# Eight-core gated cross-attention with an int8 feed-forward: transposed maxima in a scores bank, keys and values two heads earlier, batch 1's q, v and x spread over the first slots, constant matmuls between them

## The chip, the cores and the metric

The kernel runs on the eight cores of one Trainium2 chip. Each core takes two of the sixteen batches and all weights; the cores exchange nothing. The metric is the device time of the slowest core in microseconds, the median over runs. The profile is of one execution, on the slowest of its cores (core 6).

## What is computed

For each batch (256 rows of 256 numbers, 16 heads of 16) the reference computes

```python
xn = (x - mean(x)) / sqrt(var(x) + 1e-5)
q, k, v = xn @ Wq.T + bq, ctx @ Wk.T + bk, ctx @ Wv.T + bv        # per head: 16 columns
scores = where(mask == 0, -1e9, (q @ k.T) / 4)
x = x + tanh(g_xattn) * (softmax(scores) @ v @ Wo.T + bo)
y = (x - mean(x)) / sqrt(var(x) + 1e-5)
y_int, rhs_int = round(y / (rowmax|y| / 127)), round(rhs / (colmax|rhs| / 127))
x = x + tanh(g_ffn) * (y_int @ rhs_int) * y_scale * rhs_scale
```

## The kernel before

Everything is written out by hand: five engine programs, each in its own fixed order, tied by semaphores. B = 2 batches of H = 16 heads give HEADS = 32 heads in a row, in GROUPS = 8 groups of G = 4. q and k are kept as a high and a low fp32r part, stacked by DMA (stack_q, stack_k on SyncE) over 64 partitions, so that one matmul of 64 rows computes a head's scores.

**The start.** TensorE projects k, q and v of batch 0 and k and v of batch 1, with constant matmuls (keep_warm) between. count_zeros and ScalarE's raise_flag tell whether the mask holds a zero; TensorE loads the flag (L926) and branches. Here no mask is zero.

**The slots.** slots() walks n = 0, 1, 2, ...; the programs of ScalarE and VectorE walk the same n. For each even n below 32, scores_by_query(n) (L730) writes the scores of heads n and n+1, queries on partitions, into two of the four s1 banks; VectorE's reduce_scores (L498) takes their negative row maxima. transpose_max(g) (L775) at slot 4g+4 turns a group's maxima into rows in the bank half mix[:, 1]; ScalarE's evacuate_max (L377) copies them to max_row. scores_by_key(n - LAG) (L754 adds the maxima, L759 the scores, keys on partitions) fills two of three s2 banks, and ScalarE's exp_head (L365) makes probs of each. values(g) (L788) at slot 4g + VALUES_AFTER multiplies four heads' probs with v_ones (v and a column of ones) into mix[:, 0]; evacuate_strip on ScalarE copies the result. LAG is 8 and VALUES_AFTER 14. In slot 1 project_q(1) projects q of batch 1; slot 3 has VectorE's quantise_rhs (L489 to L493, after rhs_in is loaded), slot 24 sum_rows, slot 31 transpose_rhs and spread_rhs_scale.

**GpSimd's order.** After neg_ident its program reads:

```python
            pool.wait_ge(sm["rhs_step"], 3)
...
            for b in range(B):
                pool.memset(va[b][:, :, :, R:STRIP], 1.0).then_inc(sm["ones_ready"], 1)
            pool.wait_ge(sm["ones_ready"], 1 + B)
```

The tile names of va are v_ones in the profile. After that come out_bias, wo_mean, wo_centred, xb and xc.

**The end.** PARTS divides the strips into five sets; transpose_strips(n) (L800), VectorE's normalise(n) (L506, L509), transpose_attn (L812), a bias add (evacuate_attn), project_out (L836) and VectorE's quantise(b) (L544 to L565) follow one another. STRIPS, ATTN_SLOT, OUT_SLOT, ATTN_LAST and Y_SLOT give the slots. Where one n has several steps, VectorE does normalise, evacuate_attn, quantise in that order. After the slots: project_out(1, 0), the last strips, ffn of batch 0 (L864), transpose_last (L817) and project_last (L843) for the last 8 heads of batch 1, 12 constant matmuls (L682), transpose_y (L854) and ffn of batch 1.

Of the kernel before, what the change touches and what calls it, by code (L numbers as in the profile page):

```python
# [30 lines left out]
LAG = 8  # L31
VALUES_AFTER = 14
# [9 lines left out]
def build(nc, x, ctx_t, mask, params, wq, wk, wv, wo, bo, rhs_t, out):  # L42
    with ExitStack() as stack:
# [96 lines left out]
        q_bank = [[s1[2][:, 0], s1[3][:, 0]], [s2[0][:, 0], s2[0][:, 1]]]  # L140
        x_bank, v_bank = [s2[0], s2[0]], [s2[1], mix]
        rhs_bank, spread_bank = s1[2], s1[3][:, 0]

        values_bank = [mix] * (GROUPS - 1) + [s2[1]]
        strip_bank = [s1[0], s1[1], s1[1], s1[1], s2[0]]
        attn_bank = {(0, 0): s1[2][:, 0], (0, 1): s1[2][:, 1], (1, 0): s1[2][:, 0]}
        last_bank = [s1[1][:, 0], s2[1][:, 0]]
        o_bank = [s1[3], s1[0]]
        y_bank = [[s2[2][:, 0], s2[2][:, 1]], [s2[0][:, 0], s2[2][:, 0]]]
        ffn_bank = [[s1[2][:, 0], s1[2][:, 1]], [mix[:, 0], s2[1][:, 0]]]  # L150
# [30 lines left out]

        SLOTS = HEADS - G + VALUES_AFTER + 2

# [46 lines left out]
        def _(sp):  # L230
# [16 lines left out]
            sp.dma_start(rhs_in[:], rows_of(rhs_t)).then_inc(sm["rhs_loaded"], 16)  # L247
            for f in range(2):
                stack_k(sp, 1, f, k_hi, "k_hi_ready", (0, 1))
                stack_k(sp, 1, f, k_lo, "k_lo_ready", (2, 3))  # L250
            for f in range(2):
                stack_q(sp, 1, f, HIGH, q_stacked[1][f])
                stack_q(sp, 1, f, LOW, q_stacked[1][f])
# [91 lines left out]
        def _(act):  # L345
# [21 lines left out]
            def evacuate_v(b):  # L367

                act.wait_ge(sm["v_projected"], b + 1)
# [3 lines left out]
            def evacuate_max(g):  # L373
# [3 lines left out]
                act.activation(max_row[g % 2][:], mix[:, 1], ACT.Copy).then_inc(sm["max_row_ready"], 1)  # L377
# [45 lines left out]
            evacuate_v(1)  # L423
            evacuate_x(1)
            for n in range(SLOTS):
                if 0 <= n - LAG < HEADS:
                    exp_head(n - LAG)
                for g in range(GROUPS):
                    if n == max_slot(g) + 1:
                        evacuate_max(g)  # L430
                    if n == values_slot(g) + 1:
                        evacuate_strip(g)
                if n == Q_SLOT:
                    for f in range(2):
                        high_q(1, f)
                if n == ATTN_LAST:
                    evacuate_attn()
            evacuate_y(0, 0)
            evacuate_y(0, 1)
            evacuate_last()  # L440
# [8 lines left out]
        def _(dve):  # L449
# [51 lines left out]
            def normalise(n):  # L501
# [6 lines left out]
                for t in range(T):  # L508
                    dve.tensor_tensor(attn[b][:, t, gs[0] * G * R:(gs[-1] + 1) * G * R].rearrange("p (h r) -> p h r", r=R),  # L509
                                      heads[:, t, :, 0:R], inv[:, t].unsqueeze(2).broadcast_to([P, G * len(gs), R]),  # L510
                                      ALU.mult).then_inc(sm["attn_ready"], 1)

# [134 lines left out]
        def _(pe):  # L647
# [14 lines left out]
            def project_q(b):  # L662
                if b == 0:
                    pe.wait_ge(sm["wq_loaded"], 16)
                pe.wait_ge(sm["xt_ready"], b + 1)
                for f in range(2):
# [3 lines left out]
            def project_v(b):  # L670
                if b == 0:
                    pe.wait_ge(sm["wv_loaded"], 16)
                for n in range(T * DH):
                    t, d = divmod(n, DH)
# [21 lines left out]
            def transpose_rhs():  # L696

                pe.wait_ge(sm["rhs_rounded"], DH)
                pe.wait_ge(sm["s1_reduced"], HEADS // 2)
# [16 lines left out]
            def scores_by_query(i, masked):  # L716
# [21 lines left out]
            def scores_by_key(i, masked):  # L738
# [4 lines left out]
                if i == 0:  # L743
                    pe.wait_ge(sm["pick_ready"], 2)
                    pe.wait_ge(sm["q_lo_ready"], 2 * B)
                    pe.wait_ge(sm["v_ready"], B)
                elif i == 2:
                    pe.wait_ge(sm["k_lo_ready"], 2 * B)
# [19 lines left out]
            def transpose_max(g):  # L768
                pe.wait_ge(sm["s1_reduced"], 2 * g + 2)
                if g == 0:  # L770
                    pe.wait_ge(sm["v_ready"], B)
                elif g >= 3:
                    pe.wait_ge(sm["strips_ready"], g - 2)
                for t in range(T):
                    last = pe.transpose(mix[:, 1, t * P:(t + 1) * P], neg_max[:, g, t], ident[:])  # L775
# [205 lines left out]
```

## Time and profile before

| what | us |
|---|---|
| median of 3 runs (lowest, highest) | 76.76 (76.26, 76.84) |
| the profiled execution | 76.95 |
| its span on core 6, the slowest | 75.2 |
| spans of the other cores | 71.0 to 74.0 |

The span runs from the first to the last instruction of a core. The granted clock is given as a share of TensorE's full 2.4 GHz; 0.50 is 1.2 GHz. A timeline row gives start, length (from the first start to the last end of the merged instructions), engine, line, operation, tiles and count, and in brackets the idle time before it with what ended it. Matmuls overlap, so the distance to the next row's start is often shorter than the length.

### The profile page before, as it was taken

The numbers are of one execution on the slowest core, as the hardware profiler recorded it, in microseconds if no ns is written. First come the engines' busy times: TensorE is split into PE (matmuls) and PEld (weight loads), VectorE is DVE, ScalarE is ACT, GpSimd is POOL, SyncE is SP. The second block draws the span as 40 slices with busy tenths as digits, with TensorE's granted clock in tenths as the row PEclk, the third lists the DMA queues.
The fourth block names the chain that finished last, engine by engine and source line by source line (L and its number), as shares of the span: only waits on it lengthen the run. The fifth ranks groups of instructions, "written<-read, shape, count | busy, mean of one in ns | idle before, by whom it ended". The sixth has DMA issues, their size and how long they took to land.

```text
span 75.2 us, 1394 instructions; the slowest of 8 cores (71.0 to 75.2 us)
## 1 busy us (share of the span) xinstructions
PE 62.1 (83%) x502; PEld 44.5 (59%) x502; DVE 44.1 (59%) x97; ACT 32.9 (44%) x73; POOL 25.9 (34%) x50
## 2 busy tenths in 40 slices
PE   5993799999861399899999999999999999986400
PEld 6992688787631177664566575758668564663100
DVE  0063079890629995905395769845744955379820
ACT  3310135434240206575396969793754541434300
POOL 5941000180000580002000005999995470045800
PEclk9999999999999955555899999999999999999996
DMA  0969996765558555534000000000000000000052
GB/s 3 253 117 297 309 309 243 240 220 198 188 107 312 198 200 197 197 101 160 0 4 9 0 0 4 0 0 9 0 0 0 0 0 0 9 0 0 21 189 83
DMA packets 7064, 7.85 MB, mean 104 GB/s; under 512 B 912, under 2 KB 5648, under 8 KB 7056
## 3 DMA queue, kind: packets, MB, share of 16 engines
q1 hardware_dynamic: 6480, 7.34, 30.7%
q10 hardware_dynamic: 576, 0.40, 1.6%
q8 instruction: 5, 0.08, 0.5%
q14 instruction: 3, 0.02, 0.1%
HBM read 3.02 MB, written 0.52 MB: 47 GB/s over the span
## 4 chain that ended last, share of the span: by engine, by line
PE 65%; DVE 13%; DMA 8%; ACT 5%; issue 2%; SPq 1%; DVEq 1%
PE s L651 10%; PE mix L788 10%; DMA ctx_in<-in_ctx_t 8%; PE s L754 8%; PE s L730 8%; PE s L759 6%; PE mix L775 4%; PE s L836 3%; DVE neg_max L498 3%; PE s L675 3%; PE s L800 3%; PE mix L675 2%; DVE amax L552 2%; PE s L854 2%; PE s L687 1%
## 5 line engine op out<-in xcount | busy, mean ns | idle before, releaser
L498 DVE TENSOR_REDUCE neg_max<-s 128x4 f32<-128x1024 f32 x16 | 19.4, 1222 | 9.1 <-PE s L730 8.9
L365 ACT ACTIVATE probs<-s 128x512 f32<-128x512 f32 x32 | 17.4, 595 | 12.5 <-PE s L759 12.2
L730 PE MATMUL s<-k_stack,q_stack 64*128 64x256 f32 x64 | 8.8, 363 | 1.3 <-DVE neg_max L498 1.3
L730 PEld LDWEIGHTS s<-k_stack,q_stack 64*128 64x128 f32 x64 | 5.6, 218 | 5.6 <-issue 4.8
L788 PE MATMUL mix<-probs,v_ones 128*32 128x256 f32 x112 | 8.4, 419 | 0.3
L754 PE MATMUL s<-max_row,pick 64*128 64x512 f32 x32 | 8.3, 512 | 0.4 <-ACT probs L365 0.4
L270 POOL TENSOR_TENSOR rstd<-var_eps,neg_half 128x2 f32<-128x2 f32 x4 | 2.8, 706 | 15.3 <-DVE var_eps L459 10.0
L759 PEld LDWEIGHTS s<-q_stack,k_stack 64*128 64x128 f32 x64 | 7.3, 221 | 0.9
L682 PE MATMUL s<-const-bfloat16-1.0 128*128 128x128 bf16 x72 | 6.9, 280 | 0.8 <-PEq L973 0.8
L759 PE MATMUL s<-q_stack,k_stack 64*128 64x256 f32 x64 | 7.3, 310 | 0.0
L682 PEld LDWEIGHTS s<-const-bfloat16-1.0 128*128 128x128 bf16 x72 | 6.6, 133 | 1.0 <-issue 0.7
L775 PE MATMUL mix<-ident,neg_max 128*128 128x128 f32 x16 | 4.0, 337 | 2.3 <-DVE neg_max L498 2.3
L651 PE MATMUL s<-ctx_in,wk_in 128*128 128x256 f32 x16 | 4.0, 384 | 1.7 <-DMA ctx_in<-in_ctx_t 1.7
L788 PEld LDWEIGHTS mix<-probs,v_ones 128*32 128x32 f32 x112 | 3.4, 116 | 2.8 <-issue 1.7
L348 ACT ACTIVATE k_hi<-s,param 128x256 fp32r<-128x256 f32 x4 | 1.8, 472 | 6.9 <-PE s L651 6.9
L324 POOL TENSOR_SCALAR xc<-xb,x_mean 128x256 f32<-128x256 f32 x4 | 4.6, 1154 | 0.2
L754 PEld LDWEIGHTS s<-max_row,pick 64*128 64x128 f32 x32 | 3.6, 217 | 1.8 <-issue 1.1
L377 ACT ACTIVATE max_row<-mix 128x256 fp32r<-128x256 f32 x8 | 3.1, 391 | 2.6 <-PE mix L775 2.6
L651 PEld LDWEIGHTS s<-ctx_in,wk_in 128*128 128x128 f32 x16 | 2.9, 190 | 2.1 <-issue 1.8
L651 PE MATMUL s<-xt,wq_in 128*128 128x256 f32 x16 | 3.9, 389 | 0.3 <-ACT xt L359 0.3
L775 PEld LDWEIGHTS mix<-ident,neg_max 128*128 128x128 f32 x16 | 1.8, 155 | 3.6 <-DVE neg_max L498 2.7
L294 POOL TENSOR_SCALAR rhs_round<-rhs_in,rhs_amax 128x256 f32<-128x256 f32 x2 | 0.9, 482 | 8.5 <-DVE rhs_amax L493 8.5
(111 smaller groups left out, 93.5 us busy)
## 6 DMA issues: line engine op xcount, KB each, us to landing
k_stack<-k_hi SPq DMA_DIRECT2D x8, 128.0 KB, 2.3
k_stack<-k_lo SPq DMA_DIRECT2D x8, 128.0 KB, 2.1
q_stack<-q_lo SPq DMA_DIRECT2D x8, 128.0 KB, 2.2
q_stack<-q_hi SPq DMA_DIRECT2D x6, 128.0 KB, 2.1
x_in<-in_x SPq DMA_DIRECT2D x2, 256.0 KB, 5.2
ctx_in<-in_ctx_t SPq DMA_DIRECT2D x2, 256.0 KB, 6.6
mask_in<-in_mask SPq DMA_DIRECT2D x2, 256.0 KB, 6.6
out<-res SPq DMA_DIRECT2D x3, 128.0 KB, 2.4
```

The costliest lines, as they stand in the source:

```text
L324: pool.tensor_scalar(xc[b][:, t, 0:D], xb[b][:, t], x_mean[b][:, t:t + 1], 0.0, ALU.subtract, ALU.add).then_inc(sm["xc_ready"], 1)
L365: act.activation(probs[:, i % PROBS], s2[i % S2_BANKS][:], ACT.Exp, scale=SCALE).then_inc(sm["probs_ready"], 1)
L377: act.activation(max_row[g % 2][:], mix[:, 1], ACT.Copy).then_inc(sm["max_row_ready"], 1)
L498: dve.tensor_reduce(neg_max[:, g, :, c:P:HALF].rearrange("p t j -> p j t"), s1_pairs[m % 2][:], AXX, ALU.max, negate=True).then_inc(sm["s1 ...
L651: last = pe.matmul(dst(n), left(d, n), right(d, n), start=(d == 0), stop=(d == DH - 1))
L675: last = pe.matmul(v_bank[b][:, t], ctx_in[b][:, d, t * P:(t + 1) * P], wv_in[:, d], start=(d == 0), stop=(d == DH - 1))
L682: pe.matmul(bank[:, 0, 0:P], warm, warm, start=True, stop=True)
L730: last = pe.matmul(s1[(i + j) % S1_BANKS][:, qt], qs[b][rows, f, c, qt * P:(qt + 1) * P], ks[b][rows, f, c], start=True, stop=not masked)
L754: pe.matmul(s2[(i + j) % S2_BANKS][:], pick[rows, c % 2], shift[rows], start=True, stop=False, skip_group_check=True)
L759: last = pe.matmul(s2[(i + j) % S2_BANKS][:, kt], ks[b][rows, f, c, kt * P:(kt + 1) * P], qs[b][rows, f, c], start=False, stop=not masked, ...
L775: last = pe.transpose(mix[:, 1, t * P:(t + 1) * P], neg_max[:, g, t], ident[:])
L788: last = pe.matmul(values_bank[g][STRIP * j:STRIP * (j + 1), 0], va[b][:, kt, h + j], probs[:, (G * g + j) % PROBS, kt], start=(kt == 0), ...
```

## The change

- LAG becomes 6 and VALUES_AFTER 12: keys and values come two slots earlier. values(7) goes behind the slots.
- The maxima are transposed into max_bank = s1[3][:, 0] instead of mix[:, 1]; the scores that overwrite this bank (odd pairs, from head 6 on) wait for max_row_ready. The values' wait for max_row_ready goes.
- Batch 1's x transposes go from ahead of slot 0 to slot 2, its v projection to slots 2 and 8 (one half each), its q to slots 4 and 5. 28 constant matmuls come in slots 0 (6), 2 (6), 4 (6) and 5 (10), and 8 ahead of the flag's load. ScalarE evacuates q in slot 5 and v in slot 9, VectorE takes the low parts in slot 6.
- VectorE's quantise_rhs goes from slot 3 to slot 12; rhs_in is issued behind batch 1's stacks of k. GpSimd's program is not touched.
- The strips of groups 0 to 4 are copied by VectorE, the others by ScalarE.
- The end is reordered and its banks are dealt out anew: strips 1 in slot 33, project_out of batch 0 in slot 35 (36 before), transpose_attn(1, 0) and the last residual in slot 37; values(7), strips 3 and 4, project_out(1, 0), transpose_last, the y transposes, project_last, ffn of batch 0.

```diff
-LAG = 8
-VALUES_AFTER = 14
+LAG = 6
+VALUES_AFTER = 12
...
-        q_bank = [[s1[2][:, 0], s1[3][:, 0]], [s2[0][:, 0], s2[0][:, 1]]]
+        q_bank = [[s1[2][:, 0], s1[3][:, 0]], [s2[2][:, 0], s2[2][:, 1]]]
...
+        max_bank = s1[3][:, 0]
...
-        SLOTS = HEADS - G + VALUES_AFTER + 2
+        SLOTS = HEADS + LAG + 1
...
-        STRIPS = {0: HEADS, 1: HEADS, 2: HEADS + 4}
+        STRIPS = {0: HEADS, 1: HEADS + 1, 2: HEADS + 4}
         ATTN_SLOT = HEADS + 2
-        OUT_SLOT = HEADS + 4
-        ATTN_LAST = HEADS + 7
-        Y_SLOT = HEADS + 8
-        MEANS_SLOT = HEADS - LAG
+        OUT_SLOT = HEADS + 3
+        ATTN_LAST = HEADS + 5
+        RHS_AMAX_SLOT = 12
+        MEANS_SLOT = HEADS - 8
         RHS_SLOT = HEADS - 1
-        Q_SLOT = 1
+        V_SLOTS = {2: 0, 8: 1}
+        Q_SLOTS = {4: 0, 5: 1}
+        V_READY, Q_READY = 9, 5
+        WARM_SLOTS = {0: 6, 2: 6, 4: 6, 5: 10}
...
-                act.activation(max_row[g % 2][:], mix[:, 1], ACT.Copy).then_inc(sm["max_row_ready"], 1)
+                act.activation(max_row[g % 2][:], max_bank, ACT.Copy).then_inc(sm["max_row_ready"], 1)
...
-                    if n == values_slot(g) + 1:
+                    if n == values_slot(g) + 1 and g > H // G:
                         evacuate_strip(g)
-                if n == Q_SLOT:
+                if n == Q_READY:
                     for f in range(2):
                         high_q(1, f)
+                if n == V_READY:
+                    evacuate_v(1)
...
-                if n == Q_SLOT:
+                if n == Q_READY + 1:
                     for f in range(2):
                         low_q(1, f)
-                if n == Q_SLOT + 2:
+                for g in range(H // G + 1):
+                    if n == values_slot(g) + 1:
+                        evacuate_strip(g)
+                if n == RHS_AMAX_SLOT:
                     quantise_rhs()
...
                     pe.wait_ge(sm["s1_reduced"], i // 2 - 1)
+                if i >= 6 and i // 2 % 2:
+                    pe.wait_ge(sm["max_row_ready"], (i // 2 - 1) // 2)
...
                 pe.wait_ge(sm["probs_ready"], G * g + G)
-                pe.wait_ge(sm["max_row_ready"], min(g + 3, GROUPS))
                 if g == 0:
                     pe.wait_ge(sm["ones_ready"], 1 + B)
+                    pe.wait_ge(sm["v_ready"], B)
...
                         scores_by_query(n, masked)
+                    if n in WARM_SLOTS:
+                        if n == 0:
+                            pe.wait_ge(sm["v_ready"], 1)
+                        keep_warm(WARM_SLOTS[n], s2[1])
+                    if n == 2:
+                        transpose_x(1)
+                    if n in V_SLOTS:
+                        project_v(1, V_SLOTS[n])
+                    if n in Q_SLOTS:
+                        project_q(1, (Q_SLOTS[n],))
                     if 0 <= n - LAG < HEADS and n % 2 == 0:
                         scores_by_key(n - LAG, masked)
...
                     if n == ATTN_LAST:
                         transpose_attn(1, 0)
-                    if n == Y_SLOT:
-                        transpose_y(0, 0)
-                        transpose_y(0, 1)
-                        transpose_strips(3)
                         start_last_residual()
+                values(GROUPS - 1)
+                transpose_strips(3)
+                transpose_strips(4)
                 project_out(1, 0)
-                transpose_strips(4)
+                transpose_last(0)
+                transpose_last(1)
+                transpose_y(0, 0)
+                transpose_y(0, 1)
+                project_last(0)
+                project_last(1)
                 ffn(0, 0)
                 ffn(0, 1)
-                transpose_last(0)
-                transpose_last(1)
-                project_last(0)
-                project_last(1)
-                keep_warm(12, s1[1])
+                keep_warm(12, s2[1])
```

## Rows read from the trace of the kernel before

**Rows 1.** The page's part 5: the costliest group: busy and mean ns; idle before.
```profile
L498 DVE TENSOR_REDUCE neg_max<-s 128x4 f32<-128x1024 f32 x16 | 19.4, 1222 | 9.1 <-PE s L730 8.9
```

**Rows 2.** The view of cores: span and mean granted clock.
```profile
core 0: 72.5 us, clock 0.943
...
core 6: 75.2 us, clock 0.924
```

**Rows 3.** Windows, core 6, then core 0: busy us by engine, PEclk, DMA share, GB/s.
```profile
22.00:24.00 2.00, 0.00 (x0) 0.00 (x0) 1.83 (x3) 0.13 (x1) 0.00 (x0) 1.00 0.85 297
...
26.40:34.00 7.60, 7.20 (x42) 5.53 (x44) 4.93 (x5) 3.81 (x8) 1.44 (x4) 0.50 0.52 173
...
36.80:50.00 13.20, 12.89 (x150) 8.31 (x146) 10.63 (x10) 10.69 (x23) 4.01 (x8) 1.00 0.01 2
...
23.40:30.20 6.80, 5.68 (x32) 4.07 (x32) 5.76 (x9) 2.27 (x6) 2.56 (x6) 0.51 0.58 203
```

**Rows 4.** The view of line L926, core 6: the flag's load, ns and start.
```profile
L926 PEldq TENSOR_LOAD <-flag x1: 637/637/637, 17.1 to 17.1; - x1
```

**Rows 5.** Timeline, core 6, first slots: start, length, engine, line, operation.
```profile
17.92 0.65 PE L687 MATMUL s<-ident,xn 128*128 128x128 f32 x4
...
18.50 0.50 PE L730 MATMUL s<-k_stack,q_stack 64*128 64x256 f32 x4
...
19.26 1.99 PE L651 MATMUL s<-xt,wq_in 128*128 128x256 f32 x8 [0.25 <-ACT xt L359]
...
22.16 0.88 DVE L469 SCALAR_TENSOR_TENSOR q_lo<-s,param,q_hi 128x256 fp32r<-128x256 f32 x2 [1.81 <-ACT q_hi L348]
```

**Rows 6.** Timeline, core 6: the amax of rhs and GpSimd's work behind it.
```profile
24.09 0.68 DVE L489 TENSOR_REDUCE rhs_amax<-rhs_in 128x2 f32<-128x512 f32 x1
...
25.27 0.94 POOL L294 TENSOR_SCALAR rhs_round<-rhs_in,rhs_amax 128x256 f32<-128x256 f32 x2 [8.51 <-DVE rhs_amax L493]
...
26.85 0.99 POOL L300 MEMSET v_ones<- 128x512 f32 x2
```

**Rows 7.** Timeline, core 6: the first group of values.
```profile
34.41 1.93 PE L788 MATMUL mix<-probs,v_ones 128*32 128x256 f32 x16
```

**Rows 8.** Timeline, core 6, PE, in the slots with values.
```profile
43.59 0.40 PE L754 MATMUL s<-max_row,pick 64*128 64x512 f32 x2
...
44.16 0.44 PE L775 MATMUL mix<-ident,neg_max 128*128 128x128 f32 x2
...
45.73 1.07 PE L788 MATMUL mix<-probs,v_ones 128*32 128x256 f32 x16
...
49.22 1.07 PE L788 MATMUL mix<-probs,v_ones 128*32 128x256 f32 x16
```

**Rows 9.** Timelines of core 2: PE waiting for exp, and ScalarE, at full clock.
```profile
30.19 0.50 PE L754 MATMUL s<-max_row,pick 64*128 64x512 f32 x2 [0.49 <-ACT probs L365]
...
29.45 1.09 ACT L365 ACTIVATE probs<-s 128x512 f32<-128x512 f32 x2 [0.84 <-PE s L759]
30.96 1.09 ACT L365 ACTIVATE probs<-s 128x512 f32<-128x512 f32 x2 [0.42 <-PE s L759]
31.93 0.39 ACT L377 ACTIVATE max_row<-mix 128x256 fp32r<-128x256 f32 x1
```

**Rows 10.** Timeline, core 6, the end.
```profile
52.19 1.04 PE L800 MATMUL s<-ident,strips 128*128 128x128 f32 x8
...
53.82 1.07 PE L788 MATMUL mix<-probs,v_ones 128*32 128x256 f32 x16
...
56.56 1.90 PE L836 MATMUL s<-wo_centred,attn_t 128*128 128x257 f32 x8
...
58.14 0.42 DVE L544 TENSOR_TENSOR centred<-s,xc 128x256 f32<-128x256 f32 x1 [0.59 <-PE s L836]
...
60.12 0.85 DVE L565 TENSOR_SCALAR y_round<-centred,to_steps 128x256 f32<-128x256 f32 x2
...
65.39 0.46 PE L817 MATMUL s<-ident,attn 128*128 128x128 f32 x2
...
67.15 0.86 PE L682 MATMUL s<-const-bfloat16-1.0 128*128 128x128 bf16 x12
```

More of the change, by code:

```diff
@@ L139, in build @@
         k_bank = [[s1[0][:, 0], s1[1][:, 0]], [s2[2][:, 0], s2[2][:, 1]]]
-        q_bank = [[s1[2][:, 0], s1[3][:, 0]], [s2[0][:, 0], s2[0][:, 1]]]
+        q_bank = [[s1[2][:, 0], s1[3][:, 0]], [s2[2][:, 0], s2[2][:, 1]]]
         x_bank, v_bank = [s2[0], s2[0]], [s2[1], mix]
[L142 to L150, printed above, removed]
+        rhs_bank, spread_bank = s1[0], s1[1][:, 0]
+        max_bank = s1[3][:, 0]
+        values_bank = [mix] * (GROUPS - 1) + [s2[2]]
+        strip_bank = [s1[2], s1[0], s1[0], s1[0], s2[0]]
+        attn_bank = {(0, 0): s1[1][:, 0], (0, 1): s1[1][:, 1], (1, 0): s1[1][:, 0]}
+        last_bank = [s2[1][:, 0], s1[0][:, 0]]
+        o_bank = [s1[2], s1[3]]
+        y_bank = [[s1[1][:, 0], s1[1][:, 1]], [s1[1][:, 0], s2[0][:, 0]]]
+        ffn_bank = [[mix[:, 0], mix[:, 1]], [s2[2][:, 0], s1[0][:, 0]]]
         def centred(t):
@@ L246, in _ @@
             stack_q(sp, 0, 1, LOW, q_stacked[0][1])
-            sp.dma_start(rhs_in[:], rows_of(rhs_t)).then_inc(sm["rhs_loaded"], 16)
             for f in range(2):
@@ L250, in _ @@
                 stack_k(sp, 1, f, k_lo, "k_lo_ready", (2, 3))
+            sp.dma_start(rhs_in[:], rows_of(rhs_t)).then_inc(sm["rhs_loaded"], 16)
             for f in range(2):
@@ L511, in normalise, with evacuate_strip @@
                                       ALU.mult).then_inc(sm["attn_ready"], 1)
+            def evacuate_strip(g):
+                dve.wait_ge(sm["pv_done"], g + 1)
+                b, n = divmod(g, H // G)
+                dve.tensor_copy(strips[b][:, n], values_bank[g][:, 0]).then_inc(sm["strips_ready"], 1)
             def evacuate_rhs():
@@ L660, in project_k, with project_q, project_v @@
                             lambda d, n: ctx_in[b][:, d], (f,)).then_inc(sm["k_projected"], 1)
-            def project_q(b):
+            def project_q(b, fs):
                 if b == 0:
                     pe.wait_ge(sm["wq_loaded"], 16)
-                pe.wait_ge(sm["xt_ready"], b + 1)
-                for f in range(2):
+                    pe.wait_ge(sm["xt_ready"], 1)
+                elif fs[0] == 0:
+                    pe.wait_ge(sm["xt_ready"], B)
+                    pe.wait_ge(sm["k_lo_ready"], 2 * B)
+                for f in fs:
                     project(lambda n: q_bank[b][n], lambda d, n: wq_in[:, d, n * P:(n + 1) * P],
                             lambda d, n: xt[b][:, d], (f,)).then_inc(sm["q_projected"], 1)
-            def project_v(b):
+            def project_v(b, t):
                 if b == 0:
                     pe.wait_ge(sm["wv_loaded"], 16)
-                for n in range(T * DH):
-                    t, d = divmod(n, DH)
+                for d in range(DH):
                     last = pe.matmul(v_bank[b][:, t], ctx_in[b][:, d, t * P:(t + 1) * P], wv_in[:, d],
@@ L769, in transpose_max @@
                 pe.wait_ge(sm["s1_reduced"], 2 * g + 2)
[L770 to L773, printed above, removed]
                 for t in range(T):
-                    last = pe.transpose(mix[:, 1, t * P:(t + 1) * P], neg_max[:, g, t], ident[:])
+                    last = pe.transpose(max_bank[:, t * P:(t + 1) * P], neg_max[:, g, t], ident[:])
                 last.then_inc(sm["max_transposed"], 1)
@@ L794, in transpose_strips @@
                 pe.wait_ge(sm["strips_ready"], (H // G) * b + gs[-1] + 1)
-                pe.wait_ge(sm["s1_reduced"], HEADS // 2)
-                if n in (2, 3):
+                if n == 0:
+                    pe.wait_ge(sm["s1_reduced"], HEADS // 2)
+                elif n == 1:
+                    pe.wait_ge(sm["rhs_q_ready"], 1)
+                elif n < 4:
                     pe.wait_ge(sm["attn_ready"], T * n)
+                else:
+                    pe.wait_ge(sm["probs_ready"], HEADS)
                 for t in range(T):
@@ L851, in transpose_y @@
                 else:
[L852 removed]
+                    pe.wait_ge(sm["attn_t_ready"], DH + 1)
                 for d in range(DH):
@@ L859, in ffn @@
                 if b == 0:
-                    pe.wait_ge(sm["attn_t_ready"], DH + 1)
+                    pe.wait_ge(sm["strips_ready"], GROUPS - 1)
                 else:
@@ L918, in _ @@
             keep_warm(6, s2[1])
-            project_q(0)
+            project_q(0, (0, 1))
             project_k(1, (0, 1))
             count_zeros()
-            project_v(0)
-            project_v(1)
+            project_v(0, 0)
+            project_v(0, 1)
+            keep_warm(8, mix)
             pe.wait_ge(sm["flag_ready"], 1)
```

24 lines of the change are left out of this document (10 added, 14 removed).

## The prediction

> All times are microseconds of core 6, the slowest, unless another core is named. "Slot n" is a pass of the loop in slots(); "scores" are the matmuls of L730 (for the maxima), "keys" those of L754 and L759 (for the probabilities).
>
> **What bounds the kernel now.** I read the page's cost table first [rows 1]: VectorE's score reductions, the group that costs most, take 1.22 each. The view of cores [rows 2] then shows core 6 with the longest span, 75.2, and core 0 with 72.5. The windows [rows 3] say why. On core 6 PE did nothing from 22 to 24, its granted clock then fell from 1.00 (2.4 GHz) to 0.50 (1.2 GHz), and it was still 0.50 through 26.4 to 34. Core 0 had it at 0.51 from 23.4 to 30.2 only. From 36.8 to 50 the clock is 1.00 and PE is busy 12.89 of 13.2: that stretch is PE's. The timelines, read last, give the idle time its cause. Batch 1's q is projected in slot 1 [rows 5], its second half lands at 22.16 + 0.88 on VectorE, and only then comes the reduction of pair 1, so the maxima of group 0 are late and PE waits. The first value matmuls start at 34.41 at half clock [rows 7]. After them a group of four heads takes 49.22 - 45.73 = 3.49 [rows 8].
>
> **The first slots.** The v projection of batch 1 (8 matmuls) leaves the place ahead of the branch. That gives nothing by itself. The flag's load starts at 17.1 and takes 0.64 [rows 4], and the transposes of x start right after the branch, at 17.92 [rows 5]. The load waits for ScalarE's flag, which stands in the same place. What is gained is that those transposes now follow the first scores: the scores of slot 0 start at 17.92 and not 18.50, 0.58 earlier. Then PE has, up to the end of q in slot 5: three score groups at 0.45 (0.50 in the row, overlapping the next), 28 constant matmuls at 1.8 (12 take 0.86 [rows 10], so 28 some 2.0, or 1.6 when chained), the transposes 0.6, half of v 1.0, q 2.0 (8 matmuls take 1.99 [rows 5], and half of v is 4 like them), the max transposes 0.4. The sum is 7.15, so q(1) is done at 25.1. VectorE's reductions 0, 1 and 2 run one behind the other beneath it, so PE does not stand idle there, and the clock holds. The constant matmuls cost nothing against the idle time of before; on a path bound by PE they would cost all of the 1.8, which is part of what follows.
>
> **From q to the first values.** Scores of slot 6 (0.5), reduction 3 (1.22 + 0.13 of start), both low halves of q (0.88): 27.8. Keys of slot 8 need the low halves, so they start there. Exp follows 0.77 after their start, two exps take 1.09, the copy of the maxima 0.39 [rows 9]: 30.0 to 30.1. The changed kernel keeps the transposed maxima in the bank that the scores of slot 10 overwrite, so these wait for that copy (30.1), keys of slot 10 follow at 30.4 and scores of slot 12 at 31.1. PE then has keys and max transposes, and reaches values(0) at about 32.9. It would do so 1.5 before the 34.41 of now.
>
> It finds the gate shut. values(0) waits for ones_ready = 1 + B, the two memsets of the v_ones tiles on GpSimd. In GpSimd's program they stand behind rhs_round and rhs_diag, and those wait for rhs_step = 3, VectorE's quantise_rhs. The change moves quantise_rhs from slot 3 to slot 12, behind reduction 6, but leaves GpSimd's order alone. Today the amax starts at 24.09, rhs_round at 25.27 (1.18 later), the memsets at 26.85 for 0.99 [rows 6]: the tiles are ready 27.84, 3.75 after the amax starts, and 6.6 before values need them. That slack covers it today. In the changed kernel the scores of slot 12 end at 31.5. VectorE is with reduction 5 until 31.7, and reduction 6 ends at 32.95. Then 3.75 gives 36.7, and values(0) starts at 36.75. **PE stands still for 3.9**, with all its later work in order behind, and starts values 2.3 later than before. This is the step I trust most: each link is a semaphore in the code with a duration in a row. The earlier DMA of the k stacks and the later one of rhs_in do not matter to it. rhs_in was there for the amax at 24.09 when SP issued it ahead of the batch 1 stacks of k; behind them it comes some 5 later and still 3 ahead of 32.95.
>
> **The clock after that.** Idle stretches of 2 brought the half clock on core 6, so 3.9 should as well. PE at half clock is busy without a gap in the stage that follows, as it nearly was before the clock came back (7.20 of 7.6) [rows 3]. Values took 1.93 at half clock against 1.07 at full [rows 7, 8], 1.8 times, so a group of 3.49 takes about 6.2. I take 3.4 of half clock, which is half of core 0's 6.8: 0.55 of a group gets done that would take 2.2 at the new pace, 1.2 lost. Bounds: nothing lost, and twice that for core 0's whole length (2.4).
>
> **The pace of a group.** Before, one pair of slots has the max transposes and the other has the values. With LAG 6 and VALUES_AFTER 12 both fall into the slots divisible by 4. The light slot then has scores and keys alone. Keys of the next slot need the third-last head's exp: 0.77 from keys to exp [rows 9], and 30.19 - 29.45 = 0.74 from exp to the next keys [rows 9], with only the scores (0.4) between them to fill it. The round, from the keys that precede the max transposes: exp 0.77, two exps and the copy, 30.96 to 31.93 + 0.39, so 1.36; scores may go at about 2.15 (by PE's own queue: keys 0.6, transposes 0.4, values 1.07, also about 2.1); scores to keys 0.35 to 0.4; 0.77; 0.74. That is 4.0, against 3.49. Strip copies moved to VectorE wait for values there, but the next reduction waits for the same PE anyway. Four groups lie between values(0) and values(4): 16.0, and 17.2 with the clock's 1.2. Before it was 49.22 - 34.41 = 14.8, with the rest of the half clock in it. So +2.4. The lower bound is today's pace, 14.0 at full clock.
>
> **Values(4) to values(5).** Before, 53.82 - 49.22 = 4.6 [rows 8, 10], with two sets of strip transposes (1.0 of PE) that now come behind values(5). After: values 1.0, scores 0.4, keys 0.6, rhs transposes and spread 1.0, keys 0.65, max transposes 0.45, sum 4.1: -0.5.
>
> **The end.** From values(5) as zero. Strips 0 and 1 end at 1.95 (values 1.0, twice 0.48; eight such transposes take 1.04 [rows 10]), keys 28 until 2.6. The two attn transposes now meet normalise(1), done 3.2, until 3.6. project_out stands one slot behind them with no cover, so it waits for VectorE's bias add until 4.15, and its results are there 1.58 later, 5.7 (L836 at 56.56, the consumer at 58.14) [rows 10]. quantise(0) is now ahead of normalise(2) on VectorE (slot 35 against 36; before, both had slot 36 with normalise first). Its rounding ended 60.12 + 0.85, 2.83 after it began, so normalise(2) starts about 8.4 and ends 9.15. PE has keys 30, values(6) and strip 2 until 7.75 and then waits 1.4 at transpose_attn(1, 0), with values(7) behind it. After it: 0.5, the residual 0.9, values(7) 1.0 to 11.5, ScalarE's strip 0.45, strip 4 and normalise 1.7: the first L817 at 13.7. Before: 65.39 - 53.82 = 11.57. That is +2.15, and two y transposes put between L817 and the last projection add 0.13: +2.3. Lower bound: no longer than before (0), if VectorE takes less than I sum; upper +3.5.
>
> **Sum:** +2.3 + 2.4 - 0.5 + 2.3 = +6.5. The profiled run took 76.95 with a span of 75.2; the median is 76.76, 0.2 less. 76.76 + 6.5 = 83.3. Cores with a short half-clock stretch before lose 2 to 3 more and reach nearly the same end, so the largest of eight is likelier above: 83.5.
>
> **Against a rule.** In the densest stretch the granted clock is 1.00 [rows 3], and I leave it so. The Trainium skill, "TensorE: Matmul & The Clock Gate", section "Seeing it yourself", says that a die whose cores run dense matmuls is held at 13/16 clock; by it an estimate of the four groups' PE work would be about 16/13 as long, some 3 more. The trace disagrees, with 12.89 of 13.2 busy at 1.00.
>
> **The rivals.**
> - *A, the sum as told* (0.60): 82.0 to 85.5.
> - *B, the gate holds and the half clock comes, but pace and end are as before* (0.17). The groups then take 14.0 + 1.5, +0.7 against 14.8. 76.76 + 2.3 + 0.7 - 0.5 = 79.3, up to 81.9 where half of my additions hold. For it: my pace rests on one pair of rows at the end of a half-clock stretch. Against: the waits are in the code.
> - *C, the half clock lasts as long as core 6's before or comes twice* (0.14): 2 to 4 more, 85.5 to 88.
> - *D, the clock is lowered through the dense stretch too* (0.02). A quarter of the way from 3.49 to the half-clock group of 6.2 is 0.7 a group, and with the end some 5 more: over 88. The rule above is of this kind, and [rows 3] speak against it.
> - *E, the gate is not shut, faster* (0.04). VectorE would have to reach slot 12 early enough that the memsets end before 32.9, the amax starting by 29.1. Then values(0) starts 1.5 earlier, the groups take 14.0 (-0.8), -0.5, and with the end as before 74.0. It decides at values(0) before 35.7 if pace and end are as before: -0.8 - 0.5 = -1.3 against 34.4. With my pace and end it must be 31.4. Against it: scores 12, in PE's order behind q, v and the bank wait, would have to end 3.8 earlier.
> - *F, all cancels* (0.03): values(0) at 35.7 and nothing else longer, 76.8.
>
> A measurement of this kernel tells about 1% from no change. Slower by over 1%: A to D, 0.93. Within 1%: 0.03. Faster: 0.04. The range goes from 80.0 to 87.0: it leaves out E, F, the low part of B and the high ends of C and D.
>
> **What would show it.** Right: values(0) starts over 3 after the max transposes of slot 12, right behind GpSimd's second v_ones memset, near 36.7; the amax of rhs near 33; a granted clock of 0.5 shortly after; groups of about 4 with PE waiting for exp; PE waiting over 1 for L509 near the end. Wrong: v_ones ready before PE gets there, groups of 3.5, or the end from values(5) in 11.6 to L817. If the first values start before 34, the forecast fails altogether.

## The result and the profile after

| | before | after |
|---|---|---|
| median of the runs | 76.51 (75.7 to 76.84) | 89.93 (88.47 to 90.16) |
| ratio, 95% interval | | 1.164 (1.143 to 1.185) |
| profiled execution | 76.95 | 88.47 |
| its span, core 6 in both | 75.2 | 86.7 |

The change makes the kernel 13.4 slower at the median, where 6.7 was forecast. In some executions of every kernel here the cores of a die show a lower granted clock and the time is a few per cent longer, and the ratios leave these out. By the ratio the loss is some 12.5 (88.73 less 88.73/1.164). Every execution of the changed kernel lies above the upper end of the range, 87.0. The profiled execution is the shortest of those measured, so its trace shows 11.5 of the loss.

Lines of the new kernel: values L802 (before L788), max transposes L789 (L775), scores L748 (L730), keys L772 and L777 (L754, L759), rhs amax L495 (L489), the memsets L304 (L300), project_out L855 (L836), the last attn transposes L836 (L817). The page's head and its clock row after:

```profile
span 86.7 us, 1467 instructions; the slowest of 8 cores (82.9 to 86.7 us)
PE 65.4 (75%) x538; PEld 46.4 (54%) x538; DVE 45.6 (53%) x102; ACT 31.7 (37%) x68; POOL 25.9 (30%) x50
...
PEclk9999999985899995555558999999999999999975
```

The timeline of core 6 around the first values, which answers to [rows 6] and [rows 7]:

```profile
33.62 0.68 DVE L495 TENSOR_REDUCE rhs_amax<-rhs_in 128x2 f32<-128x512 f32 x1
...
34.79 0.94 POOL L298 TENSOR_SCALAR rhs_round<-rhs_in,rhs_amax 128x256 f32<-128x256 f32 x2 [19.00 <-DVE rhs_amax L499]
...
36.38 0.99 POOL L304 MEMSET v_ones<- 128x512 f32 x2
...
37.47 1.93 PE L802 MATMUL mix<-probs,v_ones 128*32 128x256 f32 x16 [3.79 <-issue]
```

GpSimd waited 19.0 for the amax. The memsets end at 37.37, and PE starts values at 37.47 after 3.79 of idle time. The page gives "issue" as releaser, so it does not name what the wait for several semaphores ended with; the memset's end 0.1 ahead points to the memset, and e1 below settles it. The windows of core 6 (busy by engine, then the granted clock), which answer to [rows 3]:

```profile
18.00:28.00 10.00, 10.00 (x76) 7.75 (x73) 5.13 (x6) 2.90 (x6) 0.00 (x0) 0.83 0.60 194
28.00:32.50 4.50, 2.52 (x25) 1.74 (x24) 2.75 (x5) 2.55 (x7) 0.00 (x0) 0.98 0.52 183
32.40:33.60 1.20, 1.15 (x6) 0.83 (x6) 1.20 (x2) 0.49 (x2) 0.00 (x0) 0.50 0.33 112
34.00:37.40 3.40, 0.00 (x0) 0.00 (x0) 0.63 (x3) 0.81 (x2) 2.57 (x6) 0.50 0.45 111
37.50:46.00 8.50, 7.67 (x55) 4.13 (x56) 2.88 (x3) 2.55 (x5) 0.44 (x1) 0.50 0.01 3
47.00:58.00 11.00, 8.52 (x100) 5.75 (x104) 8.24 (x10) 6.20 (x12) 2.95 (x5) 1.00 0.01 2
```

A mean of 0.83 over 18 to 28 is 3.4 at half clock. PE was busy 2.52 of 4.5 from 28 to 32.5, and at 32.4 the clock fell to 0.50 (1.2 GHz). That is 1.3 before the wait at the gate began (37.47 - 3.79 = 33.68), so on this core the wait did not start the half clock. The clock stayed there through the wait, with PE idle from 34 to 37.4, and for the first 8.5 of values and keys. On cores 1, 3, 4 and 7 it had also fallen before the wait; on cores 0, 2 and 5 it fell in the midst of it. In the last window the clock is full, but PE is busy 8.52 of 11, where [rows 3] had 12.89 of 13.2. The reason is in one group of that stretch, to be read beside [rows 8]:

```profile
53.60 1.07 PE L802 MATMUL mix<-probs,v_ones 128*32 128x256 f32 x16
...
54.60 0.44 PE L789 MATMUL s<-ident,neg_max 128*128 128x128 f32 x2
...
55.08 0.38 ACT L381 ACTIVATE max_row<-s 128x256 fp32r<-128x256 f32 x1 [0.28 <-PE s L789]
...
55.61 0.51 PE L748 MATMUL s<-k_stack,q_stack 64*128 64x256 f32 x4 [0.56 <-ACT max_row L381]
55.92 0.43 PE L772 MATMUL s<-max_row,pick 64*128 64x512 f32 x2
...
56.62 1.09 ACT L369 ACTIVATE probs<-s 128x512 f32<-128x512 f32 x2 [1.15 <-PE s L777]
57.27 0.50 PE L772 MATMUL s<-max_row,pick 64*128 64x512 f32 x2 [0.45 <-ACT probs L369]
...
57.93 1.07 PE L802 MATMUL mix<-probs,v_ones 128*32 128x256 f32 x16
```

A group takes 57.93 - 53.60 = 4.33. TensorE does the values first and then the max transposes. ScalarE has finished its exps 0.28 before the transposes are there, and its copy comes after both. The next scores wait 0.56 for that copy, and the keys one slot on wait 0.45 for exp. I had worked with the transposes first and 4.0. The end, to be read beside [rows 10]:

```profile
62.53 1.07 PE L802 MATMUL mix<-probs,v_ones 128*32 128x256 f32 x16
...
67.14 1.97 PE L855 MATMUL s<-wo_centred,attn_t 128*128 128x257 f32 x8 [0.67 <-DVE attn_t L533]
...
72.44 0.41 PE L831 MATMUL s<-ident,attn 128*128 128x128 f32 x2 [1.08 <-DVE attn L515]
...
76.85 0.46 PE L836 MATMUL s<-ident,attn 128*128 128x128 f32 x2 [0.27 <-DVE attn L515]
```

### The profile page after: what moved, and what is told of

Its sections match the earlier page's. It is cut to its first block, busy times and chain, and to the rows that moved or that the text cites. A ratio compares the mean times of both kernels' runs of the same rounds, so it can differ in the third digit from the quotient of the medians.

```text
span 86.7 us, 1467 instructions; the slowest of 8 cores (82.9 to 86.7 us)
## 1 busy us (share of the span) xinstructions
PE 65.4 (75%) x538; PEld 46.4 (54%) x538; DVE 45.6 (53%) x102; ACT 31.7 (37%) x68; POOL 25.9 (30%) x50
## 4 chain that ended last, share of the span: by engine, by line
PE 51%; DVE 14%; DMA 12%; ACT 9%; issue 7%; SPq 2%; DVEq 1%
PE mix L802 9%; PE s L772 6%; PE s L748 6%; DMA q_stack<-q_lo 6%; DMA ctx_in<-in_ctx_t 6%; ACT probs L369 5%; PE s L665 5%; PE s L777 4%; PE s L789 3%; PE s L698 3%; ACT max_row L381 3%; DVE attn L515 2%; PE s L703 2%; PE s L855 2%; DVE amax L563 2%
## 5 line engine op out<-in xcount | busy, mean ns | idle before, releaser
L748 PE MATMUL s<-k_stack,q_stack 64*128 64x256 f32 x64 | 8.3, 334 | 5.9 <-ACT max_row L381 4.0
L802 PE MATMUL mix<-probs,v_ones 128*32 128x256 f32 x112 | 9.2, 455 | 3.8 <-issue 3.8
L748 PEld LDWEIGHTS s<-k_stack,q_stack 64*128 64x128 f32 x64 | 5.7, 206 | 8.3 <-issue 8.2
L772 PE MATMUL s<-max_row,pick 64*128 64x512 f32 x32 | 8.3, 503 | 2.4 <-ACT probs L369 2.1
L698 PE MATMUL s<-const-bfloat16-1.0 128*128 128x128 bf16 x100 | 9.2, 262 | 0.8 <-PEq L999 0.8
L698 PEld LDWEIGHTS s<-const-bfloat16-1.0 128*128 128x128 bf16 x100 | 8.2, 121 | 1.4 <-issue 1.0
L777 PEld LDWEIGHTS s<-q_stack,k_stack 64*128 64x128 f32 x64 | 7.3, 212 | 0.7
L777 PE MATMUL s<-q_stack,k_stack 64*128 64x256 f32 x64 | 7.2, 301 | 0.0
L802 PEld LDWEIGHTS mix<-probs,v_ones 128*32 128x32 f32 x112 | 3.4, 123 | 6.7 <-issue 5.1
L381 ACT ACTIVATE max_row<-s 128x256 fp32r<-128x256 f32 x8 | 3.1, 385 | 10.2 <-PE s L789 10.2
L522 DVE COPY strips<-mix 128x256 f32<-128x256 f32 x5 | 2.1, 423 | 8.0 <-PE mix L802 8.0
L772 PEld LDWEIGHTS s<-max_row,pick 64*128 64x128 f32 x32 | 3.5, 206 | 4.5 <-ACT probs L369 3.2
L789 PE MATMUL s<-ident,neg_max 128*128 128x128 f32 x16 | 3.7, 317 | 0.0
```

The costliest lines, as they stand in the source:

```text
L381: act.activation(max_row[g % 2][:], max_bank, ACT.Copy).then_inc(sm["max_row_ready"], 1)
L698: pe.matmul(bank[:, 0, 0:P], warm, warm, start=True, stop=True)
L748: last = pe.matmul(s1[(i + j) % S1_BANKS][:, qt], qs[b][rows, f, c, qt * P:(qt + 1) * P], ks[b][rows, f, c], start=True, stop=not masked)
L772: pe.matmul(s2[(i + j) % S2_BANKS][:], pick[rows, c % 2], shift[rows], start=True, stop=False, skip_group_check=True)
L777: last = pe.matmul(s2[(i + j) % S2_BANKS][:, kt], ks[b][rows, f, c, kt * P:(kt + 1) * P], qs[b][rows, f, c], start=False, stop=not masked, ...
L789: last = pe.transpose(max_bank[:, t * P:(t + 1) * P], neg_max[:, g, t], ident[:])
```

## The loss by stretches

Core 6 in both traces, from the rows above and the values in the first stretch (37.47, 44.07, 49.28, 53.60, 57.93):

| stretch | before | after | change | forecast |
|---|---|---|---|---|
| start to values(0) | 34.41 | 37.47 | +3.1 | +2.3 |
| values(0) to values(4) | 14.8 | 20.5 | +5.7 | +2.4 |
| values(4) to values(5) | 4.6 | 4.6 | 0.0 | -0.5 |
| values(5) to the last attn transposes | 11.6 | 14.3 | +2.8 | +2.2 |
| from there to the end | 9.8 | 9.8 | 0.0 | +0.1 |
| sum | 75.2 | 86.7 | +11.5 | +6.5 |

The forecast's own term was +6.5, and its 83.5 has 0.2 more for the slowest of eight. At full clock four groups of 4.33 are 17.3, so the half clock took about 3.1 of the second stretch, and the pace 3.3 against four groups of 3.49 (14.0). The 14.8 of before held 0.8 of half clock, so the two add up to 6.4 less 0.8. Against the forecast of 6.5 the trace has 5.0 more: 1.9 in the half clock (3.1 for 1.2), 1.3 in the pace of the four groups (17.3 for 16.0), 0.8 in the start, 0.5 from values(4) to values(5), and 0.6 less 0.1 in the last two rows.

## The experiments

Each run has its own runs of the kernel before beside it, on the same chip. The time is set by the slowest core, which is the one that started late or had a long half-clock stretch, so "typical core" below is the median span over all cores and runs. The kernel before was measured in three sets: with e1 to e4, with e5 to e8 and with e9 to e11. The column "as in the ratio" is the median of the executions that a ratio uses, with their number.

| kernel | median | as in the ratio | typical core |
|---|---|---|---|
| before, in the three sets | 76.14, 76.75, 76.22 | 76.3, 76.8, 76.1 | 73.0, 73.9, 73.5 |
| changed | 89.93 | 88.73 (2) | 84.2 |
| e1 | 81.41 | 81.27 (1) | 77.65 |
| e2 | 84.12 | 84.00 (3) | 81.2 |
| e3 | 81.48 | 79.67 (1) | 76.05 |
| e4 | 86.79 | 83.67 (2) | 80.6 |
| e5 | 79.10 | 78.46 (2) | 75.8 |
| e6 | 77.23 | 76.53 (3) | 74.0 |
| e7 | 75.44 | 75.44 (3) | 72.1 |
| e8 | 73.94 | 73.83 (2) | 70.1 |
| e9 | 75.00 | 74.82 (3) | 71.6 |
| e10 | 77.55 | 77.55 (4) | 75.05 |
| e11 | 79.48 | none | 75.05 |

**e1, the gate alone.**

```diff
+            for b in range(B):
+                pool.memset(va[b][:, :, :, R:STRIP], 1.0).then_inc(sm["ones_ready"], 1)
             pool.wait_ge(sm["rhs_step"], 3)
...
-            for b in range(B):
-                pool.memset(va[b][:, :, :, R:STRIP], 1.0).then_inc(sm["ones_ready"], 1)
```

> The changed kernel with one edit: GpSimd sets the ones of both v_ones tiles ahead of its wait for rhs_step, not behind rhs_round and rhs_diag. Theory G (the gate: the first values wait for these memsets): values(0) starts 3.5 to 4 earlier against slot 0, right behind the max copy and keys of slot 12, and the half-clock stretch that followed the idle time shrinks with it, so the time falls by 4 to 6, to 84 to 86; the groups stay at 4.3. Theory O (the order of values and max transposes in a slot and the bank wait carry the loss, and values would be held by something else anyway): under 1 gained, 89 or more.

Measured: 81.41, typical core 77.65. The fall is 8.5 at the median, 7.5 as in the ratio, and 6.6 on a typical core: more than either theory gave. Core 0 starts values(0) at 31.3 (35.2 in the changed kernel), and its groups are still 4.3. What I sized too low is what the idle time did to the clock. Windows of core 0 of e1:

```profile
18.00:28.00 10.00, 9.47 (x80) 7.11 (x80) 6.72 (x7) 3.42 (x8) 0.00 (x0) 1.00 0.52 161
28.00:46.00 18.00, 13.23 (x152) 8.46 (x152) 12.67 (x17) 11.41 (x24) 2.40 (x7) 1.00 0.31 88
```

PE is busy only 13.23 of 18, and the clock is full throughout. With the gate, the same core had it at half for 10.2, from 34.4 on, inside a wait of 4.3. Leaving out the last stage, four cores of e1 have no half clock and the others have 3.4 to 6.8 of it; in the changed kernel the eight have 10.2 to 17.1. One late memset cost 3.9 of waiting, and the other 2.7 of a typical core go with the longer half clock.

**e2, the order in the slot alone.**

```diff
                     for g in range(GROUPS):
                         if n == max_slot(g):
                             transpose_max(g)
+                    for g in range(GROUPS):
                         if n == values_slot(g):
                             values(g)
```

> The changed kernel with one edit: in a slot that has both, TensorE transposes the maxima before it does the values, not after. The memsets stay late. Theory O (the scores two slots on wait for the copy of the maxima, and with values ahead of the transposes the copy cannot run beneath them): a group at full clock falls from 4.33 to 4.0, the wait of the scores for the max copy from 0.56 to about 0.1, over the groups some 1.3 to 1.6 gained, 88 to 88.7. Rival: exp, not the copy, is what a group waits for, and the group stays at 4.3: 89.9.

Measured: 84.12, ratio to before 1.103 (1.095 to 1.110), typical core 81.2. The pace is as expected: values start at 40.7, 44.7, 48.6 and 52.5 on core 2, 3.93 a group. The gain is far larger than the 1.3 to 1.6 that I gave it: 5.8 at the median, 4.7 as in the ratio, 3.0 on a typical core. Values(5) to the last attn transposes is 14.0 on that core against 14.3 in the changed kernel, so the end has little part in it. Values(4) to (5) fell from 4.6 to 4.2, and values(0) to (1) from 6.6 on every core to between 5.2 and 6.0. The first groups run at half clock, where values take 1.93, and with the old order that whole time comes ahead of the copy. The half clock ahead of the last stage is shorter too, 3.4 to 10.2 on the cores of e2 against 10.2 to 17.1; how much of the gain is due to that was not separated.

**e3, both.** The edits of e1 and e2.

> The changed kernel with both edits: memsets ahead of the wait for rhs_step, and max transposes ahead of values. If the two causes add up: 82.5 to 84.5. If only one of them counts, the same as the better of the two alone. What is left above the kernel before is then the pace of 4.0 a group against 3.49 (some 2.5), the longer end (some 2.7), less the earlier first values.

Measured: 81.48, below the range expected, but at the median no better than e1. A typical core does gain: 76.05 against 77.65, and as in the ratio it is 79.67 against 81.27, though from one execution each. In the other three of e3 one core ends at 79.4 to 80.2, above all others. In the profiled execution, one of these, the seven others ended at 74.5 to 76.6, and core 1, whose first scores came at 20.1 where the others had 17, ended at 79.4. A group of core 0 shows the pace:

```profile
43.35 1.07 PE L802 MATMUL mix<-probs,v_ones 128*32 128x256 f32 x16
...
44.07 0.39 ACT L381 ACTIVATE max_row<-s 128x256 fp32r<-128x256 f32 x1
...
44.60 0.50 PE L748 MATMUL s<-k_stack,q_stack 64*128 64x256 f32 x4 [0.18 <-ACT max_row L381]
...
46.25 0.50 PE L772 MATMUL s<-max_row,pick 64*128 64x512 f32 x2 [0.45 <-ACT probs L369]
...
47.28 0.42 PE L802 MATMUL mix<-probs,v_ones 128*32 128x256 f32 x4
```

The copy now runs beneath the values, the scores wait 0.18 and not 0.56, and the wait for exp is the same 0.45. The group takes 3.93, where the forecast had 4.0.

**e4, the bank wait alone, in the kernel before.**

```diff
                     pe.wait_ge(sm["s1_reduced"], i // 2 - 1)
+                if i >= 6 and i // 2 % 2:
+                    pe.wait_ge(sm["max_row_ready"], (i // 2 - 1) // 2)
```

> The kernel before with one added wait and nothing else: the scores of odd pairs from head 6 on wait for max_row_ready, as they must in the changed kernel because the maxima lie in their bank. Theory W (the wait itself is dear: a copy ends about 1.4 after its keys, scores could start 0.4 to 0.9 after them): a group goes from 3.49 to 4.6 or 4.7, six or seven groups, 81.5 to 84. Rival (TensorE's other work covers it): no change, 76.5.

Measured: 86.79 at the median, above the range expected; ratio 1.098 (1.082 to 1.115), typical core 80.6. One row of core 6 has the cause:

```profile
47.50 0.50 PE L732 MATMUL s<-k_stack,q_stack 64*128 64x256 f32 x4 [1.18 <-ACT max_row L377]
```

The groups take 4.40 at full clock, a little less than expected. Ahead of the last stage the clock was at half for 6.8 to 23.9 on the cores of the profiled execution (86.87), where before it was 3.4 to 10.2. The two executions that the ratio uses took 83.19 and 84.14, about as the theory said. A schedule that does not put some 1.2 of other work of PE beneath the copy pays for the wait.

**e5, quantise(0) cut in two.** To e3:

```diff
                 if n == OUT_SLOT:
                     quantise(0)
+                if n == OUT_SLOT + 1:
+                    finish_quantise(0)
```

(finish_quantise is the part of quantise from the step on.)

> e3 (memsets early, max transposes ahead of values) with VectorE's quantise(0) cut in two: centring, means and amax stay in slot 35, the step, its reciprocal and the rounding go behind normalise(2) in slot 36. If the order on VectorE makes PE wait at the last attn transposes of batch 1: that wait falls from 1.1 to about 0.5, values(5) to the first L817-like transpose goes from 14.1 to 13.5, the time falls by 0.6 against e3. If the longer end comes from the missing work between the attn transposes and project_out, nothing changes there (under 0.2).

Measured: 79.1, typical core 75.8 against 76.05 of e3. The two ran on different chips, where the kernel before had 73.9 and 73.0, so against it e5 is some 1.2 better; the stretch that the edit touches does not show that gain. From values(5) to the last attn transposes it went from 14.1 to 14.0. PE's wait ahead of transpose_attn(1, 0) is 0.97 and was 1.07:

```profile
58.98 0.66 PE L825 MATMUL s<-ident,strips 128*128 128x128 f32 x4
60.60 0.41 PE L837 MATMUL s<-ident,attn 128*128 128x128 f32 x2 [0.97 <-DVE attn L515]
```

VectorE idles 1.08 there before it can normalise. The way from strip transposes over the reciprocal and two products to attn takes that long by itself. The order on VectorE was the wrong cause of this wait.

**e6, e3 without the constant matmuls of the slots.**

```diff
-        WARM_SLOTS = {0: 6, 2: 6, 4: 6, 5: 10}
+        WARM_SLOTS = {}
```

> e3 without the 28 constant matmuls in slots 0 to 5 (the 8 ahead of the flag's load stay). Theory K (they hold the clock): PE gets to q 1.6 earlier, but half-clock stretches of 3 to 10 come back on most cores before values(1), and the time is the same or up to 2 longer than e3. Rival (they only delay: v, q and x alone keep PE at work enough): no half clock, first values 1 to 1.6 earlier, the time 1 to 1.5 shorter than e3.

Measured: 77.23, ratio to before 0.993 (0.987 to 1.000), typical core 74.0: 2.0 less than e3, and 1.8 less than e5, which ran on the same chip. The rival holds, and the gain is larger than it said. From the first scores to the first exp it takes 5.7 and not 7.6, and the mean granted clock is 0.970 against 0.968 in e3. Half clock of 3.4 came on three cores of the profiled execution, on two of e3's in the slots. Core 0 with the clock at full:

```profile
17.00:28.00 11.00, 9.26 (x70) 6.87 (x70) 7.34 (x8) 5.00 (x11) 0.00 (x0) 1.00 0.59 182
28.00:45.00 17.00, 14.07 (x160) 9.16 (x160) 14.17 (x19) 10.71 (x23) 4.80 (x9) 1.00 0.31 78
```

**e7, the new start in the kernel before.** The hunks of the change for x, v and q of batch 1 (both halves of v in slot 2), for the constant matmuls and q_bank, the edit of e1, and quantise_rhs in slot 8; the rest is the kernel before:

```diff
+        V_SLOTS = {2: (0, 1)}
+        Q_SLOTS = {4: 0, 5: 1}
+        Q_READY = 5
+        WARM_SLOTS = {0: 6, 2: 6, 4: 6, 5: 10}
...
-                if n == Q_SLOT + 2:
+                if n == Q_READY + 3:
                     quantise_rhs()
```

> The kernel before with the start of the changed one and nothing else of it: x, v (both halves in slot 2) and q of batch 1 in the first slots, the 28 and 8 constant matmuls, GpSimd's memsets ahead of its wait, quantise_rhs in slot 8. LAG 8, VALUES_AFTER 14, the maxima in mix and the old end stay. If the loss lies in the bank wait, the order in the slot and the end, and the start is good: first values near 31.3 against 32.6 on a common core, half-clock stretches gone or short, groups 3.5, values(5) to the last attn transpose 11.5 as before; 73.5 to 75.5, faster than before by 1 to 3. If the spread start is itself dear: 76 or more.

Measured: 75.44, ratio 0.978 (0.969 to 0.988), typical core 72.1, as expected if the start is good. Values(0) starts at 31.6 or 31.7 on cores 2, 3 and 5, groups take 3.5, and from values(5) to the last attn transposes it is 11.6.

**e8, the same without the 28 constant matmuls.** WARM_SLOTS = {} in e7.

> e7 without the 28 constant matmuls of slots 0 to 5. Theory K: half-clock stretches come back, most cores lose what they gain in an earlier q; the same as e7 to 1.5 longer, with more spread between cores. Rival (they only delay): 1 to 1.5 shorter than e7.

Measured: 73.94, ratio 0.966 (0.953 to 0.979), typical core 70.1: 2.0 less than e7, and 1.5 at the median. It is the fastest kernel of the study, faster than the kernel before and the changed one. Its cores in the profiled execution:

```profile
core 4: 69.9 us, clock 0.970
...
core 5: 68.9 us, clock 0.994
```

Half-clock stretches of 3.4 began on five cores between 28.4 and 29.3 (three cores had such a stretch in e7, of 3.4 to 6.8), and lose less than the constant matmuls would.

**e9, the end covered.** To e6:

```diff
-        OUT_SLOT = HEADS + 3
+        OUT_SLOT = HEADS + 4
...
                     if n == ATTN_LAST:
+                        values(GROUPS - 1)
                         transpose_attn(1, 0)
...
-                values(GROUPS - 1)
                 transpose_strips(3)
```

> e6 (memsets early, max transposes first, no constant matmuls in the slots) with cover at the end: project_out of batch 0 and quantise(0) back in slot 36, behind keys 30, values(6) and strips 2, and values(7) ahead of transpose_attn(1, 0). Splitting quantise moved almost nothing, so what is left of the longer end should be PE standing between the attn transposes and project_out (0.67) and ahead of transpose_attn(1, 0) (1.0), with nothing of its own to do. If so, values(5) to the last attn transposes goes from 14.1 to 12 to 12.6 and the time from 77.2 to 75.2 to 75.9. If the end is long from the two strip transposes moved behind values(5) alone (1.0) and VectorE's chain: 13.5 or more, 76.7 or more.

Measured: 75.0, ratio 0.983 (0.972 to 0.995), typical core 71.6 against 74.0 of e6. The stretch is 60.67 - 48.79 = 11.9. Core 0:

```profile
54.11 0.66 PE L819 MATMUL s<-ident,strips 128*128 128x128 f32 x4
54.60 1.90 PE L855 MATMUL s<-wo_centred,attn_t 128*128 128x257 f32 x8
56.43 1.07 PE L802 MATMUL s<-probs,v_ones 128*32 128x256 f32 x16
57.43 0.44 PE L831 MATMUL s<-ident,attn 128*128 128x128 f32 x2
```

None of these rows has an idle time in brackets: project_out no longer waits 0.67 and the transposes no longer 1.0. The stretch is 2.2 shorter than in e3 and e6, and the two waits that the new order had left bare were 1.7. The last attn transposes wait 0.63 here for 0.28 in e3, so the sum of the waits alone does not give the 2.2.

**e10, the late amax in the kernel before.**

```diff
-                if n == Q_SLOT + 2:
+                if n == 12:
                     quantise_rhs()
```

> The kernel before with one edit: VectorE's quantise_rhs in slot 12, not in slot 3; GpSimd's order as it is. Theory G: the memsets end 3.75 after the amax starts, near 35.5 on a common core, values(0) starts there and not at 32.6, half clock follows the idle time, the time rises by 3 to 6, to 80 to 82.5. Rival: with values in slot 14 the two slots between cover it: under 1.

Measured: 77.55, ratio 1.016 (1.004 to 1.027), typical core 75.05 against 73.5. The mechanism is there and the size was not. Core 0:

```profile
33.08 0.99 POOL L300 MEMSET v_ones<- 128x512 f32 x2
...
34.22 0.65 PE L788 MATMUL mix<-probs,v_ones 128*32 128x256 f32 x4 [1.29 <-POOL v_ones L300]
```

Here the profile names the memset as releaser. PE waits 1.29, because values come in slot 14 and the two slots between cover most of the chain. It waits 1.3 on five cores and 2.1 to 2.8 on the other three, where the changed kernel with VALUES_AFTER at 12 waits 3.5 to 4.3. The half clock ahead of the last stage is 6.8 to 13.7, for 3.4 to 10.2 before.

**e11, LAG 6 in e8.**

```diff
-LAG = 8
+LAG = 6
```

> e8 (the kernel before with the spread start and no constant matmuls in the slots) with LAG 6 and nothing else: the keys two slots earlier, values still in slot 4g + 14, maxima in mix, no bank wait. If the first keys of a group come too early for the copy of its maxima (copy ends 1.4 after the keys of the slot with the transposes, keys of the next slot could start 0.9 after them): a group 3.9 to 4.1 against 3.5, and the time 1 to 2 longer than e8. If only the bank wait makes that: 3.5 a group, the time as e8 or 0.5 shorter.

Measured: 79.48 at the median, typical core 75.05 against 70.1 of e8. The profiled execution has groups of 4.1 and the wait that was expected, without any bank shared:

```profile
41.23 0.44 PE L780 MATMUL mix<-ident,neg_max 128*128 128x128 f32 x2
41.60 0.50 PE L735 MATMUL s<-k_stack,q_stack 64*128 64x256 f32 x4
42.76 0.50 PE L759 MATMUL s<-max_row,pick 64*128 64x512 f32 x2 [0.65 <-ACT max_row L380]
```

With LAG 6 the first keys of a group come in the slot after its max transposes, and need the copy that ScalarE makes behind two exps. The loss is larger than I gave it: values(0) also starts later, at 31.75 at the median of the cores where e8 has 29.8. LAG 6 alone thus makes a group longer than 3.49. Of the 0.84 that a group of the changed kernel is longer, 0.40 is the order in the slot (e2, e3); how the other 0.44 divides between the earlier keys and the bank wait was not separated, since no run has the changed slots with the maxima in mix.

## Why the prediction was wrong

- **The first slots.** Scores of slot 0 came at 17.71 (forecast 17.92) on this core, held by a DMA and not by the flag, and q ended near 26.0 (forecast 25.1). The half clock was there for 3.4 in this stretch, which the forecast did not have; the other seven cores had none there.
- **From q to the first values.** The chain held link by link: amax at 33.62 (32.95), memsets 3.75 later (3.75), values(0) at 37.47 (36.75), PE idle 3.79 (3.9). e1 shows that it was this wait.
- **"The clock after that"** is the term that was mis-sized most. I took 3.4 at half clock and 1.2 lost. On core 6 the clock was at half from 32.4 for 13.7, of which 8.5 lie behind the start of values, and some 3.1 were lost. Its upper bound of 2.4 was too low as well. Nor was the half clock begun by the 3.9 of idle time, as I had it: on five of the eight cores it had begun before, and e1 shows that the wait made it longer. A high busy share did not end it soon: PE was busy 7.67 of 8.5 at half clock. Rival C had this, a half clock as long as before on core 6 or coming twice, and its 88 is still below the 88.5 of the profiled execution.
- **"The pace of a group" is the step whose mechanism failed.** The forecast set keys, max transposes, values. The loop over g has values(g) of the smaller g first, so it is keys, values, max transposes, and the copy cannot run beneath the values. 4.33 was measured where the forecast had 4.0; with the order that I had assumed e2 and e3 measure 3.93. The error was in reading the code; with the order right, the durations that it summed give the measured pace within 0.1. It took 1.3 of the miss in the four groups at full clock, and part of the half clock's 1.9 as well. The sign that set values(0) behind the max transposes of slot 12 has the same slip: these came behind it, at 39.33.
- **Values(4) to values(5)** has the same error: 4.6, not 4.1. With the order turned, e2 and e3 have 4.2.
- **The end** came to +2.8 (forecast +2.2). The waits of 0.67 and 1.08 are there, but the cause that I gave the second one, quantise(0) ahead of normalise(2), is refuted by e5. e9 takes both waits away with work for PE.
- **The constant matmuls.** The sum up to q counted them with 1.8, which was about right: e6 and e8 gain some 2.0 on a typical core without them. What the forecast did not ask is whether the first slots needed them to keep the clock. They hardly did: the mean granted clock is the same in the one pair (0.970 without, 0.968 with) and slightly lower in the other (0.971 and 0.978).
- **The rule on a lowered clock under dense work** played no part: the clock in the trace after is at one of its two levels, 1.00 from 47 to 58. The runs of all eight cores here do not show the 13/16 of the Trainium skill, "TensorE: Matmul & The Clock Gate", section "Seeing it yourself".
- **The slowest core.** A slowest core of eight, with half-clock stretches of 3.4 to 13.7 in it, spreads more than the 0.2 that I added: in the changed kernel it ends at 86.7 to 88.4, a typical core at 84.2.

The gains of the two edits do not simply add up: as in the ratio e1 gains 7.5, e2 4.7, both together 9.1; on typical cores it is 6.6, 3.0 and 8.2. Both edits shorten the same half clock, which may be why. What makes one core late in three executions of e3 was not tried.

## What to carry to other kernels

When a step is moved on one engine, follow its last consumer through the program order of the engines behind it: the ones of a v tile stood behind a rounding that had nothing to do with them. In a slot loop, write down the order in which the code really issues the transposes and the matmuls that could hide the copy, since 0.4 a group hung on it here. Idle time in front of a stage that TensorE bounds cost twice here, 3.9 of wait and some 2.7 with the longer half clock, and 28 constant matmuls on a path that waits for little else were themselves a delay of 2.0.

## What was not expected of the hardware

The half clock came with rather different stretches. In e1 PE was busy 13.23 of 18, between waits of 0.45 to 1.18, and core 0 stayed at full clock, while core 3 of the same execution was at half for 3.4 from 28.5 on. In the changed kernel core 0 was at half for 10.2, from inside a wait of 4.3 on. In e4, the added waits of 1.18 a group went with 6.8 to 23.9 at half. Cores of one execution that run the same program differ by a factor of three or four in this (3.4 to 10.2 before, 6.8 to 23.9 in e4), and which of them is the slowest changes from run to run. No run here shows why.
